# Gram-strip tiles of the next batch moved ahead of the slot loop, with other PSUM banks for maxima and values

### Which function is being tuned?

```
x = layernorm(x + softmax(where(mask != 0, q k^T / 4, -inf)) v Wo^T + bo) * ln_g + ln_b   # [8,100,512]
d2 = sq_n + sq_m - 2 * einsum('bdn,bdm->bnm', ctx, ctx)      # 512 x 512 Gram matrix over 1444 rows
idx = top_k(-d2, 8)
points = x
for i in range(4):
    p = leaky_relu(points)
    points = (w_center[i] @ p + sum_k w_neighbor[i] @ p[:, idx_k]) / 9 + points
```

### Which lines change?

- `finish` computes tiles 0 to 3 of the next batch's first strip (AHEAD = 4): tile 0 before the queries' first three chunks, tile 1 behind the fourth, tiles 2 and 3 behind the output projection. The first strip's bank, psK0, is therefore held across the first slot loop.
- The values and the ctx_hi transposes go to psA in place of psK0. The maxima's four banks are psS0, psB, psS1, psG1 (before: psS0, psS1, psA, psG1).
- psB also takes the ctx_lo transposes, so they stand behind the first of the three key products and wait for the maxima of the slot before.
- Strip tiles left for between the graph products run in the order: strip 0 tiles 4 to 8, strip 1 tiles 0 to 8, strip 0 tiles 9 to 11, strip 1 tiles 9 to 11, then strips 2 and 3. The nine parts share the smaller sum of costs.
- VectorE's `stack_tail` runs ahead of the first `graph_lo` in place of behind it. Some waits move with their banks.

```diff
@@ -141,14 +141,21 @@
 
 
 
-        work = [(k, i) for k in range(KC) for i in range(TILES)]
+        AHEAD = 4
+        LAST_LOAD = TILES - QC
+        work = ([(0, i) for i in range(AHEAD, LAST_LOAD)] + [(1, i) for i in range(LAST_LOAD)]
+                + [(k, i) for k in range(2) for i in range(LAST_LOAD, TILES)] + [(k, i) for k in range(2, KC) for i in range(TILES)])
         cost = [KC - k for k, i in work]
         n_parts = 2 * BLOCKS + 1
         parts = [[] for _ in range(n_parts)]
         for j, (k, i) in enumerate(work):
             parts[(sum(cost[:j]) * 2 + cost[j]) * n_parts // (2 * sum(cost))].append((k, i))
-        strip_parts = [[(k, min(i for kk, i in part if kk == k), max(i for kk, i in part if kk == k) + 1)
-                        for k in sorted({k for k, i in part})] for part in parts]
+        def runs(part):
+
+            heads = [j for j, (k, i) in enumerate(part) if j == 0 or part[j - 1] != (k, i - 1)]
+            return [(*part[j], part[e - 1][1] + 1) for j, e in zip(heads, [*heads[1:], len(part)])]
+
+        strip_parts = [runs(part) for part in parts]
 
 
         def bank(name):
@@ -160,7 +167,8 @@
         q_bank = psG[0]
         strip_banks = [psK[0], psS[1]]
         adj_banks = [psB, psS[0]]
-        a_banks = [*psS, psA, psG[1]]
+        a_banks = [psS[0], psB, psS[1], psG[1]]
+        v_bank = psA
         s_banks = [*psS, psA]
         turned_banks = [psS[0], psA]
         w_banks = [psA, psB, psS[0], psK[1], *psG]
@@ -616,7 +624,7 @@
                     sc.wait_ge(v_done, before + s)
                     for part in range(2):
                         sc.wait_ge(act_turned, (before + s) * 2 + part + 1)
-                        sc.activation(actT[part][:].rearrange("p t n -> p (t n)"), (psK[0], psB)[part][:, 0:D // 2].bitcast(F16),
+                        sc.activation(actT[part][:].rearrange("p t n -> p (t n)"), (v_bank, psB)[part][:, 0:D // 2].bitcast(F16),
                                       ACT.Copy).then_inc(actT_ready, 1)
 
                     sc.wait_ge(a_done, (before + s) * NG)
@@ -632,7 +640,7 @@
                                       psK[1][half_rows(e), :].rearrange("p (t n) -> p t n", n=P),
                                       ACT.Copy, scale=QK_UP / W_UP).then_inc(k_hi_ready, 1)
                     sc.wait_ge(v_done, before + s + 1)
-                    sc.activation(v_stash[:, bass.ds(s, 1), :].rearrange("p t n -> p (t n)"), psK[0][:], ACT.Copy,
+                    sc.activation(v_stash[:, bass.ds(s, 1), :].rearrange("p t n -> p (t n)"), v_bank[:], ACT.Copy,
                                   scale=1.0 / W_UP).then_inc(v_ready, 1)
                 if not last:
                     split_queries(b + 1)
@@ -867,11 +875,10 @@
                 if not first:
                     graph_start(b - 1)
                     query_leads_diag(b)
+                    stack_tail(b)
                 for k in range(BLOCKS):
                     if not first:
                         graph_lo(b - 1, k)
-                    if k == 0 and not first:
-                        stack_tail(b)
                     if k == 1 and not first:
                         query_rests(b)
                     if k == 2 and not first:
@@ -1163,27 +1170,34 @@
                     if not first:
 
                         pe.wait_ge(pv_ready, b * 2)
+                        pe.wait_ge(ctxn32_ready, b * 2)
 
                     pe.wait_ge(lo_ready, b * TILES + n)
 
                     pe.wait_ge(v_ready, at)
-                    for part, parts in enumerate((ctx_hi, ctx_lo)):
-                        dst = (psK[0], psB)[part][:, 0:D // 2].bitcast(F16)
+                    def context_turned(part):
+
+                        dst = (v_bank, psB)[part][:, 0:D // 2].bitcast(F16)
                         for t in range(KC):
                             last = nc.tensor.transpose(dst[:, t * P:t * P + P],
-                                                       parts[:, bass.ds(s * -1 + (TILES - 1), 1), t * P:t * P + P].rearrange("p s n -> p (s n)"), ident_16[:])
+                                                       (ctx_hi, ctx_lo)[part][:, bass.ds(s * -1 + (TILES - 1), 1), t * P:t * P + P].rearrange("p s n -> p (s n)"), ident_16[:])
                         if part == 1:
 
                             last = nc.tensor.matmul(psB[:, HP:HP + P], ident_16[0:nm, bass.ds(s * B + b, 1)].to_broadcast([nm, P]), mask_16[:],
                                                     start=True, stop=True)
                         last.then_inc(act_turned, 1)
 
+                    context_turned(0)
                     pe.wait_ge(k_ready, at * 2)
                     for t in range(KC):
                         nc.tensor.matmul(psK[1][:, t * P:t * P + P], bias_parts[:], bias_sel[:, KC + t:KC + t + 1].to_broadcast([P, P]),
                                          start=True, stop=False, skip_group_check=True)
                     pe.wait_ge(actT_ready, at * 2 + 1)
                     for i, (pa, pw) in enumerate(PRODUCT):
+                        if i == 1:
+
+                            pe.wait_ge(max_done, at * NG)
+                            context_turned(1)
                         if pa == 1:
                             pe.wait_ge(actT_ready, at * 2 + 2)
                         for t in range(KC):
@@ -1197,7 +1211,7 @@
                         pa, pw = PRODUCT[i]
                         cols = slice(half * D // 2, (half + 1) * D // 2)
                         for kc in range(KC):
-                            last = nc.tensor.matmul(psK[0][:, cols], actT[pa][:, kc, :], wT[2][pw][:, kc, cols],
+                            last = nc.tensor.matmul(v_bank[:, cols], actT[pa][:, kc, :], wT[2][pw][:, kc, cols],
                                                     start=i + kc == 0, stop=i == 2 and kc == KC - 1)
                         return last
 
@@ -1210,7 +1224,6 @@
                     else:
 
                         pe.wait_ge(z_ready, b)
-                        pe.wait_ge(ctxn32_ready, b * 2)
                         pe.wait_ge(near_ready, b * KC)
                     pe.wait_ge(q_max_ready, (b + 1) * NG)
                     pe.wait_ge(k_max_ready, at * 4 + 4)
@@ -1226,15 +1239,17 @@
                             last.then_inc(v_done, 1)
                 if not first:
 
-                    pe.wait_ge(v_ready, before + n)
                     for j, part in enumerate(strip_parts):
                         for k, i0, i1 in part:
+                            if (k, i0) == (1, 0):
+                                pe.wait_ge(max_done, (before + n) * NG)
                             strip(b, k, i0, i1)
                         if j == 0:
                             continue
                         if j == 1:
 
                             pe.wait_ge(max_done, (before + n) * NG)
+                            pe.wait_ge(v_ready, before + n)
                             adjacency(b - 1, 0)
                         (graph_u, graph_r)[(j - 1) % 2](b - 1, (j - 1) // 2)
                         if j == 1:
@@ -1245,8 +1260,8 @@
                 pe.wait_ge(k_ready, (before + n) * 2)
                 nc.tensor.transpose(psK[1][0:NH, 0:L], row_max[:], ident[0:L, 0:L]).then_inc(maxT_done, 1)
 
-                pe.wait_ge(max_done, (before + n) * NG)
                 pe.wait_ge(diag_ready, b * KC + KC)
+                pe.wait_ge(v_ready, before + n)
                 if not first:
                     pe.wait_ge(u_lo_ready, b * BLOCKS)
                 nc.tensor.matmul(psA[:], ones[:], diag[:], start=True, stop=True).then_inc(sq_done, 1)
@@ -1311,6 +1326,7 @@
                     last.then_inc(turned_done, 1)
                 if not last_batch:
 
+                    strip(b + 1, 0, 0, 1)
                     pe.wait_ge(near_ready, b * KC + 1)
                     queries(b + 1, range(0, KC - 1))
                     pe.wait_ge(xT_ready, b + 2)
@@ -1329,6 +1345,7 @@
                 rows_turn(0)
                 if not last_batch:
                     queries(b + 1, range(KC - 1, KC))
+                    strip(b + 1, 0, 1, 2)
 
                 pe.wait_ge(ctxn_hi_ready, b + 1)
                 for i, (pc, pw) in enumerate(PRODUCT):
@@ -1340,6 +1357,8 @@
                     for t in range(KC):
                         last = nc.tensor.matmul(psS[1][0:L, :], ctxn[pc][:, t, :], wT[3][pw][:, t, :], start=i + t == 0, stop=i == 2 and t == KC - 1)
                 last.then_inc(o_done, 1)
+                if not last_batch:
+                    strip(b + 1, 0, 2, AHEAD)
                 return tiles
 
             attend(0, True, False, tiles_of(pe, 0))
```

### What did one profiled run look like?

The page is one execution under the profiler, slowest core; times in us unless marked ns, Lnnn a source line. Parts: engine busy times, 40 slices in busy tenths (PEclk is TensorE's granted clock), DMA queues, the critical chain, the costliest instruction groups (busy, mean ns, idle before and its releaser), DMA issues.

```text
span 568.0 us, 14794 instructions
## 1 busy us (share of the span) xinstructions
PE 521.9 (92%) x5384; PEld 382.0 (67%) x5385; DVE 400.0 (70%) x851; ACT 237.6 (42%) x445; POOL 218.1 (38%) x297
## 2 busy tenths in 40 slices
PE   5698889999999999999999999999999998999866
PEld 1487766667678677666776677667766777767555
DVE  4757765966877754498589858985898589655644
ACT  3346447312755216742174217421742175313521
POOL 7000127624661011764276427642764276101000
PEclk9799979999999999999999999999999999999969
DMA  8940003030303000303040304030303030000000
GB/s 257 343 128 2 1 2 109 31 112 16 110 29 111 0 0 14 108 29 111 0 122 29 111 0 122 29 111 0 122 29 111 0 122 16 1 1 14 2 0 15
DMA packets 18659, 35.08 MB, mean 62 GB/s; under 512 B 1660, under 2 KB 1760, under 8 KB 18636
## 3 DMA queue, kind: packets, MB, share of 16 engines
q1 hardware_dynamic: 18636, 34.78, 19.0%
HBM read 33.14 MB, written 1.64 MB: 61 GB/s over the span
## 4 chain that ended last, share of the span: by engine, by line
PE 65%; DVE 18%; issue 11%; DVEq 2%; DMA 1%; SPq 1%; POOL 1%; ACT 1%; POOLq 0%; ACTq 0%
PE psK L1079 11%; PE psS L1079 10%; PE psB L1060 9%; PE psA L1048 5%; PE psS L1286 4%; DVE tile_max L854 4%; DVE q_max L808 4%; PE psK L1298 3%; PE psK L1191 3%; PE psK L1200 2%; PE psS L1290 2%; DVE marked L933 2%; PE psA L1252 1%; PE psA L1286 1%; PE psS L1221 1%
## 5 line engine op out<-in xcount | busy, mean ns | idle before, releaser
L438 POOL TENSOR_TENSOR ctx_lo<-ctx,ctx_hi 128x256 f16<-128x256 f32 x168 | 127.3, 793 | 28.5 <-ACT ctx_hi L533 28.5
L494 POOL TENSOR_TENSOR diag<-strip,ident_half 128x128 f32<-128x128 f32 x32 | 17.8, 562 | 149.6 <-ACT strip L558 149.6
L566 ACT ACTIVATE u_hi<-psA 128x400 f16<-128x400 f32 x28 | 14.1, 504 | 95.8 <-PE psA L1048 95.7
L1079 PE MATMUL psK<-ctx_hi 128*128 128x256 f16 (+1 forms) x165 | 53.2, 322 | 0.2
L1079 PE MATMUL psK<-ctx_hi,ctx_lo 128*128 128x256 f16 (+1 forms) x165 | 53.2, 322 | 0.0
L1079 PE MATMUL psK<-ctx_lo,ctx_hi 128*128 128x256 f16 (+1 forms) x165 | 53.1, 322 | 0.0
L792 DVE TENSOR_TENSOR u_lo<-psA,u_hi 128x400 f16<-128x400 f32 x28 | 16.1, 575 | 47.3 <-ACT u_hi L566 47.3
L663 ACT ACTIVATE probs<-psS,mask_cur 128x400 f32<-128x400 f32 x72 | 40.0, 595 | 12.6 <-PE psS L1290 12.6
L1079 PE MATMUL psS<-ctx_hi 128*128 128x128 f16 (+1 forms) x176 | 44.1, 274 | 0.0
L1079 PE MATMUL psS<-ctx_lo,ctx_hi 128*128 128x128 f16 (+1 forms) x176 | 43.9, 273 | 0.0
L1079 PE MATMUL psS<-ctx_hi,ctx_lo 128*128 128x128 f16 (+1 forms) x176 | 43.8, 272 | 0.0
(11 more groups left out here) (290 smaller groups left out, 1357.3 us busy)
## 6 DMA issues: line engine op xcount, KB each, us to landing
ctx<-in_ctx SPq DMA_DIRECT2D x23, 768.0 KB, 4.7
ctx<-in_ctx SPq DMA_DIRECT2D x7, 512.0 KB
xq<-in_x SPq DMA_DIRECT2D x8, 200.0 KB
xr<-in_x SPq DMA_DIRECT2D x8, 200.0 KB
out<-pts SPq DMA_DIRECT2D x8, 200.0 KB
ctx<-in_ctx SPq DMA_DIRECT2D x21, 72.0 KB
k_stash<-in_L_xattn_Wq SPq DMA_DIRECT2D x1, 1024.0 KB, 8.9
k_stash<-in_L_xattn_Wk SPq DMA_DIRECT2D x1, 1024.0 KB, 11.2
```

The source lines that it names most:

```text
L438: piece = pool.tensor_tensor(ctx_lo[0:rows, i + t, cols], landing(c, o)[0:rows, t, cols], ctx_hi[0:rows, i + t, cols], ALU.subtract)
L494: pool.tensor_tensor(diag[:, i * P:i * P + P], strips[i][:, 0:P], ident_half[:], ALU.mult).then_inc(diag_ready, 1)
L1079: last = nc.tensor.matmul(strip_banks[k % 2][:, 0:D - k * P], left[:, c, k * P:k * P + P], right[:, c, k * P:D], start=i + j == 0, stop=False)
```

### How long did it take before?

| | |
|---|---|
| median of 3 runs | 569.44 us (568.96 to 571.96) |
| profiled execution | 569.8 us, span 568.0 us |
| mean granted TensorE clock | 0.976 |
| PE busy | 521.9 us (92%) |
| DVE busy | 400.0 us (70%) |
| ACT busy | 237.6 us (42%) |
| POOL busy | 218.1 us (38%) |
| chain that ended last | PE 65%, DVE 18%, issue 11%, others 2% or less each |

### Did it help?

New time over old: 1.026, so slower.

The changed kernel takes 585.63 us (median of 4 runs, 581.76 to 588.66) against 570.70 us (4 runs, taken in turn with it) for the kernel before: a ratio of 1.026, 95% interval 1.019 to 1.033. It is slower by about 15 us, outside the range that was given (568 to 584).

The account below looks back on a forecast made before the run. It took VectorE to pace the work before the first graph product and TensorE to be gapless behind it. One-slot batches +3.5, two later batches -0.6 and slot loop +5.6 gave +8.5 us: 578 us, range 568 to 584.

Parts of the forecast that it names:

- What bounds the stage: One-slot batches: VectorE paces what precedes the first graph product, TensorE is gapless after; tiles save only by leaving that stretch.
- The stack's wait: One-slot batches, before the first r product: tail stack ahead of u_lo leaves TensorE idle 2.6 us.
- What the strip tiles computed ahead save: Gapless stretch from the first graph product on: 12 cost units leave it, at 0.16 us each, saving 2.0 us a batch.
- the result phase: Before the graph products: the first maximum moves by about 0.3 us, hidden.
- the net of a one-slot batch: Tile saving against the stack's idle time: 0.6 to 0.8 us lost a batch, +3.5 us over five.
- The slot loop: Between first and second key product: 0.7 us wait plus 0.7 us transposes, 1.4 us for each of four slots, +5.6 us.
- The two later batches with more slots: Graph stage there: ctx_lo is long done, the stack starts about 0.5 us sooner, about 0.3 us gained each.
- The strongest way to a gain that the forecast named: VectorE runs the stack earlier, seven batches keep 2.0 us each, against 5.6 us in the slot loop: 561 us; faster 0.15.

### Why was the prediction wrong: the stack's wait was found, and the loss in the one-slot batches was nearly four times what the sum gave?

The main cause is one line: VectorE makes the tail stack (tail_left and tail_right, from GpSimd's last ctx_lo) ahead of the first u_lo, for which TensorE's first r product waits. With that line alone moved in the kernel before, it took 591.42 us against 570.09; with that line alone put back in the changed kernel, it took 563.83 us against 585.63. Both ways it is worth 21 to 22 us. Without it the change would have been a gain of 0.9% (ratio 0.988 to 0.994).

- **What bounds the stage (right for the kernel before).** The prediction said that VectorE paces what stands before the first graph product and that TensorE is gapless behind it. So an extra wait of TensorE there goes into the total: with the stack moved alone in the kernel before, a wait of 2.70 us came back as 4.2 to 4.3 us in each one-slot batch, as the clock fell behind it; none of the wait was absorbed.
- **The stack's wait (right in mechanism and nearly in size).** Forecast was an idle time of 2.6 us from GpSimd's last ctx_lo, 3.5 us of stack and 0.57 us of u_lo. Measured were 2.68 to 2.69 us in each of the five one-slot batches; the stack took 3.8 us, as its first operation took 1.34 us beside a GpSimd operation, where it had taken 1.01 before.
- **What the strip tiles computed ahead save (forecast too large).** Forecast was 2.0 us a batch, set against the wait. With the stack put back a one-slot batch was only 1.1 us shorter than before (55.80 against 56.94). Behind the first points update 1.4 us were saved; in the changed kernel itself 1.25. Part of the remainder went to VectorE: the second points update now starts right behind the queries' rests (2.37 us of VectorE), where it had waited 0.28 us for TensorE before, and TensorE waits 0.2 us for the leaky input that follows it. And as the program cuts the strips into nine parts, 11 and not 12 cost units leave the stretch behind the first points update (80 before, 69 after), 1.8 us at the forecast's price of 0.16 us a unit. The last 0.2 us stay open. And 0.2 to 0.3 us were paid in the result phase, which the forecast took as hidden.
- **So the net of a one-slot batch was mis-sized: this is the step that failed, with the clock.** Forecast was +0.6 to 0.8 us, measured +1.55 and +1.59 in the two batches where the clock held (58.49 and 58.52 against 56.94 and 56.93).
- **The clock (left out).** Behind the 2.7 us idle the granted clock fell to 0.50 in three of the five batches; they took 59.99 to 60.18 us and not 58.5, about 1.6 us more each, 4.8 us in all. With the stack put back there is no idle and no such fall. No term of the sum held it. Together the five batches cost 13.0 us where 3.5 were forecast; these 9.5 us are more than the whole miss of 7.6. The mean granted clock of the whole span hardly shows the three falls (0.974 against 0.976), since falls at other places, such as the one in batch 7's second slot, were gone: the clock has to be compared stage by stage.
- **The slot loop (right a slot, not in the total).** Forecast was +1.4 us for each of four slots. The ctx_lo transposes and their wait for the maxima of the slot before took the slot period from 9.3 to 9.5 us to 10.8 to 10.9 us in three of them. The fourth, in batch 7, had already run at a lower clock in the kernel before (10.92 us) and came to 10.85. With this part alone changed the kernel took 572.94 us, +2.85 us and not +5.6; its last stage was also 2.2 us shorter, at a higher clock.
- **The two later batches with more slots (right in sign).** Forecast was a gain of 0.3 us each, apart from the slot loop. Measured were 0.9 us each: batch 2 took 1.9 us more where its two slots took 2.8 more, and batch 7 took 1.0 us less where its slot took 0.1 less. The stack starts there without a wait for GpSimd and costs 0.4 us in each (89.24 against 88.88 with it put back, 71.75 against 71.37).
- **The strongest way to a gain that the forecast named** was that VectorE runs the stack early enough to keep the saving whole. It did not: the stack stood in front of u_lo and waited 0.56 us for GpSimd's last ctx_lo, and TensorE waited 2.69 us every time.

The tiles ahead are not to blame: with none of them, and the rest of the change in place, the kernel took 595.24 us, 9.6 us more than with them.

### What carries over to other kernels?

Before an operation is moved forward in an engine's fixed order, look at when its last input lands and at what is queued behind it: a side task that waits for a slow engine should stand behind the operation that the critical engine waits for. Price a new idle time of TensorE with the clock as well: here 2.7 us of idle cost 1.6 us more in each batch in which the clock fell. And work that is taken out of a gapless stretch need not save its whole length: here 1.4 of 2.0 us came, and TensorE then waited for VectorE in a stretch that had been gapless. Read the longest link of the other engines' chains there first.

### What did the runs show of the hardware?

The same idle time of 2.7 us brought the clock down to 0.50 in three of five batches of the profiled execution of the changed kernel, and in five of five when the stack was moved alone. The changed kernel's runs lie at 581.76 us with a mean granted clock of 0.982 and at 588.66 us with 0.968. So its longest run goes with the lowest clock, and what decides in a single batch wasn't settled. And a VectorE operation that takes 0.35 us alone took 1.34 us beside a GpSimd operation that had started 0.07 us earlier.
